# Window attention: the score matmuls' wait for the exponentials, split by PSUM bank

## What was changed

TensorE no longer waits once, ahead of the four score matmuls of a window, for all four exponentials of the window before. It waits ahead of each of the four, for the exponential that read the bank which this matmul writes.

```diff
                 def scores(b, w):
                     gw = NWIN * b + w
                     pe.wait_ge(gathered, gw + 1)
-                    pe.wait_ge(exp_done, 4 * gw + 4)
                     for hp in range(NHP):
+                        pe.wait_ge(exp_done, 4 * gw + hp + 1)
                         rows = slice(32 * hp, 32 * hp + 32)
                         nc.tensor.matmul(ps[:, hp, 0:TOPK * WT], qz[rows, w].rearrange("p s t -> p (s t)"), ksel[rows, w % NBUF, :],
                                          start=True, stop=True).then_inc(s_ready, 1)
```

## What the kernel has to compute

```python
logit = jnp.einsum('npc,nqc->npq', q_win * SCALE, k_win)
topk_logit, r_idx = jax.lax.top_k(logit, TOPK)
kv_sel = jax.vmap(lambda kvn, idx: kvn[idx])(kv_pix, r_idx)
...
attn = jax.nn.softmax(jnp.einsum('bmqc,bmkc->bmqk', q_h * SCALE, k_sel), axis=-1)
o = jnp.einsum('bmqk,bmkc->bmqc', attn, v_sel)
```

## Where the time went without the edit

| what | value |
| --- | --- |
| median of 3 runs | 3608.66 us (3598.35 to 3617.16) |
| the profiled execution | 3603.17 us, span 3601.4 us |
| TensorE (PE) busy | 3163.0 us, 88% |
| VectorE (DVE) busy | 2284.5 us, 63% |
| ScalarE (ACT) busy | 1958.8 us, 54% |
| GpSimd (POOL) busy | 864.7 us, 24% |
| granted TensorE clock, mean | 0.962 of full speed |
| L403, score matmuls | 287.6 us busy, 433 ns each |
| L569, exponentials | 615.9 us busy, 476 ns each |
| L652, maxima | 504.8 us busy, 685 ns each |
| L578, copies of the transposes | 432.1 us busy, 619 ns each |

### One profiled run, no edit

The page is one execution under the profiler, slowest core; times in us unless marked ns, Lnnn a source line. Parts: engine busy times, 40 slices in busy tenths (PEclk is TensorE's granted clock), DMA queues, the critical chain, the costliest instruction groups (busy, mean ns, idle before and its releaser), DMA issues. The chain is left out here.

```text
span 3601.4 us, 153345 instructions
## 1 busy us (share of the span) xinstructions
PE 3163.0 (88%) x63114; PEld 2234.7 (62%) x63114; DVE 2284.5 (63%) x4254; ACT 1958.8 (54%) x4154; POOL 864.7 (24%) x2722
## 2 busy tenths in 40 slices
PE   6888888888888888888888657999999999995999
PEld 3655646646646546556466206888888888882555
DVE  4866866857758768668677496666666666661222
ACT  4866856847748658568577354555555555550000
POOL 3522514505405325135044010111111111110000
PEclk9999999999999999999999897999999999997999
DMA  1221221221122212212211531222222222219553
GB/s 36 46 68 49 47 79 39 46 75 41 38 80 46 63 53 47 71 46 46 78 39 40 106 76 32 56 56 69 56 62 63 56 69 56 59 48 247 165 176 107
DMA packets 202548, 245.67 MB, mean 68 GB/s; under 512 B 26757, under 2 KB 185937, under 8 KB 192435
## 3 DMA queue, kind: packets, MB, share of 16 engines
q1 hardware_dynamic: 200643, 222.41, 23.1%
q10 hardware_dynamic: 1152, 12.85, 0.9%
HBM read 105.73 MB, written 78.08 MB: 51 GB/s over the span
## 5 line engine op out<-in xcount | busy, mean ns | idle before, releaser
L569 ACT ACTIVATE shared<-ps,nmax 128x256 f32<-128x256 f32 x1568 | 615.9, 476 | 266.0 <-DVE nmax L652 266.0
L1272 DVE COPY gf<-psb 128x512 f32<-128x512 f32 x800 | 515.6, 686 | 323.1 <-PE psb L1104 315.2
L1211 ACT ACTIVATE gf<-psb 128x512 f32<-128x512 f32 x800 | 435.3, 595 | 445.5 <-PE psb L1104 445.3
L652 DVE TENSOR_REDUCE nmax<-ps 128x2 f32<-128x512 f32 x784 | 504.8, 685 | 248.4 <-PE ps L403 248.3
L326 POOL COPY ksel<-kT 128x64 f32 x1568 | 301.9, 235 | 753.1 <-DVE kT L683 654.7
L1104 PEld LDWEIGHTS psb<-vcur,ms 114*128 114x128 bf16 x12800 | 401.0, 98 | 104.3 <-issue 103.2
L1104 PE MATMUL psb<-vcur,ms 114*128 114x64 bf16 x12800 | 445.4, 193 | 6.6 <-issue 6.4
L415 PE MATMUL ps<-ident,shared 128*128 128x128 f32 x3136 | 440.7, 285 | 7.7 <-ACT probT L578 7.4
L338 POOL COPY vsel<-vtok 64x256 f32 x784 | 334.5, 452 | 438.9 <-PE ps L431 435.7
L1112 PE MATMUL psb<-gf,ux 128*32 128x128 f32 x12672 | 430.7, 276 | 6.3 <-issue 6.1
L403 PE MATMUL ps<-ksel,shared 32*128 32x256 f32 x3136 | 287.6, 433 | 168.3 <-ACT shared L569 152.9
(11 more groups left out here) (128 smaller groups left out, 3638.1 us busy)
## 6 DMA issues: line engine op xcount, KB each, us to landing
vsel<-vtok SPq DMA_DIRECT2D x784, 64.0 KB, 1.9
spectrum_scratch<-shared SPq DMA_DIRECT2D x32, 792.0 KB
xin<-spectrum_scratch SPq DMA_DIRECT2D x49, 512.0 KB, 5.2
product_scratch<-zst SPq DMA_DIRECT2D x49, 512.0 KB, 3.6
yin<-product_scratch SPq DMA_DIRECT2D x48, 448.0 KB
xs<-in_x_dram SPq DMA_DIRECT2D x8, 1568.0 KB, 6.6
x_scratch<-xs SPq DMA_DIRECT2D x8, 1568.0 KB, 6.0
x<-x_scratch SPq DMA_DIRECT2D x8, 1568.0 KB, 12.6
```

The lines of the kernel that those rows point to most:

```text
L569: nc.scalar.activation(prob[:, w % 2, hp, :], ps[:, hp, 0:TOPK * WT], ACT.Exp, bias=nmax[:, w % 2, hp:hp + 1]).then_inc(exp_done, 1)
L652: nc.vector.tensor_reduce(nmax[:, w % 2, 2 * a:2 * a + 2], ps[:, 2 * a:2 * a + 2, 0:TOPK * WT], AX.X, ALU.max, negate=True).then_inc(max_d ...
L1211: nc.scalar.activation(dst, src, ACT.Copy).then_inc(g_evac1, 1)
L1272: nc.vector.tensor_copy(dst, src).then_inc(g_evac0, 1)
```

## On the chip

Faster: a run takes 1.8% less time than it did.

The changed kernel takes 3539.96 us (median of 6 runs, 3534.98 to 3546.37), the kernel before 3602.56 us (median of 6 runs, 3598.35 to 3617.16). The ratio is 0.9819, with a 95% interval of 0.9804 to 0.9833: 62.6 us less. The profiled executions differ by 3601.4 - 3539.8 = 61.6 us in their spans.

A forecast was written before the change was run, and what follows sets the result against it. It took no engine as full: in attention, scores, maxima, exponentials, transposes and value products follow each other per window. A gain of 392 x 0.18 = 70 us, cut to 60 us for VectorE, gave 3548 us, between 3495 and 3602 us.

The forecast's parts named there:

- The sign: Whole kernel: faster by over 0.5% with chance 0.77, within 0.5% with 0.16, slower by over 0.5% with 0.07.
- the mechanism of the loop: Attention windows: first three scores, first maximum and exponentials start about 0.35 us earlier; the loop closes over two windows.
- half of the gap: TensorE's 0.35 us idle ahead of the scores: each window gains about half, 0.18 us, or 70 us over 392 windows.
- VectorE's share: VectorE in attention, busy 16.45 of 20 us, takes some gain back, as two of seven windows carry two taps: 70 becomes 60 us.
- the ends of the images: End of each image's attention: the prediction has no term for it and counts no gain or loss there.
- The way to the slower side: Four scores run one after another, 1.73 us instead of 0.71; TensorE needs 3.85 us a window, kernel near 3890 us; chance 0.07.

## Afterwards

### Why the prediction was right, and which of its terms were off

The time was forecast at 3548 us and came at 3539.96; the gain was forecast at 60 us and came at 62.6. The sign and the mechanism of the loop held; three terms were off, half of the gap, VectorE's share and the ends of the images, and that they nearly cancel is luck.

**Main cause.** In the kernel before, the loop that sets the pace is: last exponential, four scores, first maximum, exponentials, 0.05 + 0.77 + 0.73 + 1.57 = 3.12 us, with TensorE idle for 0.35 us of it. With a wait for each bank the first two scores of a window start as soon as the value products ahead of them are issued, 0.18 us before the last exponential ends instead of 0.05 us after, and the first maximum and the next exponentials with them. In the traces a window falls from 3.144 to 2.938 us, 74 us over the 360 windows from the fourth of each image on. With the four waits kept but each asking for all four exponentials, nothing starts early and the kernel took 3605.99 us, the time of the kernel before. With two waits, one for each pair of scores, it kept the whole gain (3528.67 us, 2.951 us a window).

**Half of the gap.** The forecast said that the fourth score, tied to the last exponential, holds the transposes back, so that the loop closes over two windows and each gains half. The new loop can be read off the trace: 0.70 us from the last exponential to the transposes, 397.37 - 395.31 = 2.06 us through transposes and value products to the next scores, 0.78 us to the maximum, 0.72 us to the exponentials and 1.57 us for them, 5.83 us for two windows or 2.915 us for one. In the mean over the windows from the fifth on the five parts are 0.71, 2.08, 0.80, 0.72 and 1.57 us, 5.88 us or 2.94 us for one, and 2.938 us was measured. With a quarter of the value products left out, about 0.26 us, the changed kernel gained 0.10 us per window and the kernel before 0.01 us, which fits a loop that holds them once in two windows and fits neither a full TensorE nor the old loop.

**The term of half the gap was too small:** 0.18 us was forecast per window, while 3.144 - 2.938 = 0.206 us came. The forecast took the gap of 0.35 us as all that there was. But the next scores start while the last value products still count as busy (in the trace of the changed kernel 397.37 against 396.81 + 0.63 = 397.44), so TensorE had about 0.05 us more to give: in the trace of the kernel before, transposes and value products take 395.11 to 397.22, 2.11 us, and the next scores now start 2.06 us after the transposes. The Trainium skill, "Perfetto Trace Analysis", in its table on the TensorE instruction, states that a matmul's end in the profile is estimated; the overlap here of 0.07 us agrees with that.

**VectorE's share** was forecast at 10 us, because VectorE also computes a positional term, one tap of it per window and two in two windows of seven. It was too large. In the changed kernel the first maximum starts 0.89 and 0.84 us after the first score in the two windows of seven that follow two taps, and 0.78 us in the others; half of that excess, as the loop spans two windows, adds up to some 4 us in the run. With the quarter of the value products left out the same two windows show 0.91 and 1.23 us, which takes 0.03 us from the 0.13 us that half of 0.26 would give. The longest steps of the changed kernel lie where two windows with two taps meet (3.04 us in the mean, against 2.87 to 2.95). No run took the taps away, so this is read from the traces and not shown by experiment.

**What the forecast lacked** is a term for the ends of the images, put at nothing: TensorE stalls once in the last value products of each image, 10.8 us of it in the run, by a cause that stays open; from the last window's first exponential to the projection an image takes 1.57 us longer, 12.6 us for eight. Without it the kernel would have come out near 3527 us by this sum, and the version with two waits, which has no such stall there, took 3528.67 us. So the forecast came closer in total than its terms deserved: 60 us net of VectorE's share instead of 77 us from the windows, and nothing instead of some 16 us given back at the images' ends and between the images.

**The way to the slower side,** scores that no longer run side by side, did not come about: the block of four took 0.93 us in the mean with the wait inside it, not 1.73, and four waits that all ask for the same count cost nothing (ratio 1.0003). Its price was also a little high: with 0.71 us replaced by 1.73 us and the idle 0.35 us used, a window needs TensorE for 3.12 - 0.35 - 0.71 + 1.73 = 3.79 us and not 3.85, which makes about 3870 us and not 3890.

### What to carry to other kernels

A wait ahead of a group of instructions that asks for the end of another group can be split, but count only what the split lets start on the loop: here two of four scores carried the whole gain, since the next engine takes the banks in pairs. If the last instruction of the group still stands ahead of other work in its engine's order, the loop grows longer by that work and spans two rounds, and each round gains half of the gap that was seen. And a block that turns to 100% busy after such a change may only have swallowed a wait: compare its busy time with what it took before, or take work out of the engine and see how much comes back.

### What was not expected of the hardware

A TensorE that hardly waited any more in the loop ran into stalls of 0.98 to 1.70 us at the end of each image, where "issue" is all that the profile shows. In seven images the stall comes ahead of the same instruction, with four records of value products left; the eighth image, whose code stands apart from the loop over the other seven, has 36 left. The transfers of the changed kernel from 461 to 464.3 us, around the second image's stall (463.03 to 464.28 us), are one alone (queue: packets, MB, share of 16 engines):

```profile
DMA packets 1, 0.02 MB, mean 5 GB/s; under 512 B 0, under 2 KB 0, under 8 KB 0
## 3 DMA queue, kind: packets, MB, share of 16 engines
q8 instruction: 1, 0.02, 2.0%
```

It is a load of instructions. One such packet goes ahead of each of the eight stalls: it starts 0.7 to 1.4 us before the stall, ends between 0.43 us before and 0.27 us after its start, and TensorE goes on 1.2 to 1.6 us after the packet's end. So TensorE probably waited for its code, though by these records the packet itself was over for most of the stall.

The load's place in the code differs between the kernels. In the kernel before the last two loads of an image start 4.5 to 5.6 us and 0.8 to 1.2 us ahead of the first projection, in the changed one the last starts 3.4 to 4.3 us ahead of it, among the value products. The kernel with all four waits on the same count (3605.99 us) had no such stall, but it has neither the new pace nor the changed kernel's 1029 added instructions, and its loads lie about as in the kernel before. With one wait for each pair of scores (3528.67 us), a third of the added instructions and nearly the new pace, the longest stall in these products was 0.37 us, at other places. With all the added instructions and a quarter of the value products left out (3483.86 us), which also makes the code shorter, there was none at a faster pace, 2.835 us a window. So pace and added instructions together don't always bring it; that the load was the cause, and that it hangs on where the load falls, was argued from its place and not tested.

The Trainium skill, "Runtime: NRT & Kernel Launch", section "Instruction fetch mechanics", states that an engine's code is fetched in blocks of 16 KiB and that crossing from one to the next is mostly hidden. The 518 packets of 8.49 MB on this queue, 16.4 KB each, agree with the size; hidden it was in the kernel before, and not in the changed one, if the reading above holds: there about 11 us showed.
